# Routed layers of a four-layer gated cross-attention model: results gathered back tile by tile into five buffers, x stored by tile, one step fewer in each routed layer

## The diff under test

The gathering back runs as an unrolled loop over single tiles: two indirect DMAs a tile, straight from the index table, into five buffers of their own. ScalarE scales the first row by its gate; VectorE adds the scaled second row, then adds the sum to x. In the last layer the statistics are left out, and SyncE stores each tile of x as soon as it is complete; the closing block with one store is gone. The number of steps is (4096 + experts x 255) // 256, which is 23 and 31, and the loop over steps takes an odd number by one more unrolled step.

```diff
-    CT = HS
+    NBK = 5
-        cur_slot = sb("cur_slot", [P, 2, CT, 2], I32)
-        back = [t[:].rearrange("p w h d -> p (w h) d").rearrange("p (j u) d -> p j u d", j=2) for t in (g, o32)]
+        back = sb("back", [P, NBK, 2, D])
...
-            with engine.Fori(1, NS // 2 - 1) as i:
+            with engine.Fori(1, (NS - 2) // 2) as i:
                 step(i * 2, 0, False, False, False)
                 step(i * 2 + 1, 1, False, False, False)
-            for s in (NS - 2, NS - 1):
+            for s in range((NS - 2) // 2 * 2, NS):
                 step(s, s % 2, False, False, s == NS - 1)
...
# SyncE, after the last result is stored
+            if final:
+                for t in range(NT):
+                    sp.wait_ge(added, t + 1)
+                    sp.dma_start(env.out[t * P:(t + 1) * P, :], env.x[:, t, :]).then_inc(x_out, 16)
+                sp.wait_ge(x_out, 16 * NT)
...
# GpSimd
-            def fetch(i, v, reuse):
-                if reuse:
-                    pool.wait_ge(added, (2 * i + v - 1) * CT)
-                    pool.sem_inc(g_go, 1)
-                nc.gpsimd.tensor_copy(cur_slot[:, v, :, :], slot[:, bass.ds((2 * i + v) * CT, CT), :]
-                                      ).then_inc(slot_done, 1)
-                pool.wait_ge(slot_done, 2 * i + v + 1)
-                pool.sem_inc(g_go, 1)
-                for u in range(CT):
-                    for j in range(2):
-                        pool.indirect_dma_start(back[v][:, j, u, :], None, slots_out,
-                                                bass.IndirectOffsetOnAxis(cur_slot[:, v, u, j:j + 1], 0)
-                                                ).then_inc(back_in[v], 16)
-            for v in range(2):
-                fetch(0, v, False)
-            with pool.Fori(1, NT // (2 * CT)) as i:
-                for v in range(2):
-                    fetch(i, v, True)
+            for t in range(NT):
+                if t >= NBK:
+                    pool.wait_ge(added, t - NBK + 1)
+                for j in range(2):
+                    pool.indirect_dma_start(back[:, t % NBK, j, :], None, slots_out,
+                                            bass.IndirectOffsetOnAxis(slot[:, t, j:j + 1], 0)).then_inc(back_in[t % NBK], 16)
...
# ScalarE
+            for t in range(NT):
+                act.wait_ge(back_in[t % NBK], 32 * (t // NBK + 1))
+                nc.scalar.activation(back[:, t % NBK, 0, :], back[:, t % NBK, 0, :], ACT.Copy, scale=gates[:, t, 0:1]
+                                     ).then_inc(gated_done, 1)
...
# VectorE (before: in a loop over two sets of two tiles, a multiply, a multiply-add and an add of
# two tiles each, then the statistics of both)
+            for t in range(NT):
+                a, b = back[:, t % NBK, 0, :], back[:, t % NBK, 1, :]
+                dve.wait_ge(gated_done, t + 1)
+                nc.vector.scalar_tensor_tensor(out=a, in0=b, scalar=gates[:, t, 1:2], in1=a, op0=ALU.mult, op1=ALU.add
+                                               ).then_inc(summed, 1)
+                if t and not final:
+                    dve.wait_ge(added, t)
+                    nc.vector.bn_stats(out=env.stats[:, t - 1, :], in_=env.x[:, t - 1, :])
+                dve.wait_ge(summed, t + 1)
+                nc.vector.tensor_tensor(env.x[:, t, :], env.x[:, t, :], a, ALU.add).then_inc(added, 1)
+            if not final:
+                dve.wait_ge(added, NT)
+                nc.vector.bn_stats(out=env.stats[:, NT - 1, :], in_=env.x[:, NT - 1, :])
...
-        NS = 2 * T // SLOTS + n_exp
+        NS = (2 * T + n_exp * (SLOTS - 1)) // SLOTS
...
-        store_block(nc, env, out)
```

More of the change, by code:

```diff
@@ L696, in _, with routed_block @@
             expert(n_exp - 1, 1, False)
-def routed_block(nc, env, rows, slots_out, w_up, w_down, kind, inner, routing):
+def routed_block(nc, env, rows, slots_out, w_up, w_down, kind, inner, routing, final):
     gates, slot, step_expert, step_token = routing
@@ L735, in routed_block @@
         up_in, dn_in = ([sem(f"{n}{i}") for i in range(2)] for n in ("up_in", "dn_in"))
-        g_in, back_in = ([env.dma_sem(f"{n}{i}") for i in range(2)] for n in ("rows_in", "results_in"))
+        g_in, back_in = ([env.dma_sem(f"{n}{i}") for i in range(c)] for n, c in (("rows_in", 2), ("results_in", NBK)))
         up_hi, up_ready, dn_hi, dn_ready = sem("up_hi"), sem("up_split"), sem("dn_hi"), sem("dn_split")
@@ L741, in routed_block @@
         dn_done, o_done, stored, all_stored = sem("down_done"), sem("out_done"), [sem("out0"), sem("out1")], sem("stored")
-        slot_done, added = sem("slot_cur"), sem("x_added")
-        add_own, load_go = sem("add_dve"), sem("load_go")
+        gated_done, summed, added = sem("gated"), sem("pair_summed"), sem("x_added")
+        x_out, load_go = sem("x_out"), sem("load_go")
         block = ctx.enter_context(nc.Block())
@@ L798, in _ @@
             run_steps(sp, step)
-            store(NS - 1, 1)
-            sp.wait_ge(stored[0], 16 * (NS // 2 + 1))
-            sp.wait_ge(stored[1], 16 * (NS // 2 + 1))
+            store(NS - 1, (NS - 1) % 2)
+            for w in range(2):
+                sp.wait_ge(stored[w], 16 * ((NS + 1 - w) // 2 + 1))
             sp.sem_inc(all_stored, 1)
+            if final:
[3 more added lines that the diff above has]
+                sp.wait_ge(x_out, 16 * NT)
         @block.gpsimd
@@ L895, in _ @@
             run_steps(pe, step)
-            down(NS - 1, 1, False)
+            down(NS - 1, (NS - 1) % 2, False)
         @block.scalar
@@ L955, in _ @@
             run_steps(act, step)
-            results(NS - 1, 1)
+            results(NS - 1, (NS - 1) % 2)
+            for t in range(NT):
+                act.wait_ge(back_in[t % NBK], 32 * (t // NBK + 1))
+                nc.scalar.activation(back[:, t % NBK, 0, :], back[:, t % NBK, 0, :], ACT.Copy, scale=gates[:, t, 0:1]
+                                     ).then_inc(gated_done, 1)
         @block.vector
@@ L1048, in layer_ffn @@
         if index == 2:
-            routed_block(nc, env, rows, slots_out, [ins["w_gate"], ins["w_up"]], ins["w_down"], "silu", 352, routing)
+            routed_block(nc, env, rows, slots_out, [ins["w_gate"], ins["w_up"]], ins["w_down"], "silu", 352, routing, False)
         else:
             experts_block(nc, env, y_hi, y_lo, [ins["exp_up"]], ins["exp_down"], "gelu", shared, 256, coef)
-            routed_block(nc, env, rows, slots_out, [ins["exp_up"]], ins["exp_down"], "gelu", 256, routing)
+            routed_block(nc, env, rows, slots_out, [ins["exp_up"]], ins["exp_down"], "gelu", 256, routing, True)
 def attention_weights_block(nc, env, w, rope):
@@ L3357, in layer_xattn2 @@
     env.ssm.close()
[L3361 to L3369, removed]
 LAYERS = ("xattn0", "ffn0", "xattn1", "ffn1", "xattn2", "ffn2", "xattn3", "ffn3")
@@ L3377, in build_program @@
         env = Env(nc, stack, ins)
-        env.count = 0
+        env.count, env.out = 0, out
         nc.disable_value_cache = True
```

## What the kernel has to compute

```python
def _L2_ffn_ref(hidden_states, gate_w, w_gate, w_up, w_down):     # E = 8, K = 2, I = 352
    routing_weights = softmax(x @ gate_w.T)
    topk_w, topk_i = top_k(routing_weights, 2)
    topk_w = topk_w / sum(topk_w)
    for e in range(8):
        w_e = sum(where(topk_i == e, topk_w, 0.0))
        gated = silu(x @ w_gate[e]) * (x @ w_up[e])
        out = out + w_e[:, None] * (gated @ w_down[e])

def _L3_ffn_ref(x, Wsh_up, Wsh_down, Wrt_up, Wrt_down, W_router):  # 16 routed, 2 shared, inner 256
    shared_out = sum over 2 shared experts of gelu(x @ up) @ down
    probs = softmax(x @ W_router); top_v, top_i = top_k(probs, 2)
    gate = sum(one_hot(top_i) * top_v)
    routed_out = sum over 16 experts of (gelu(x @ up) * gate) @ down
    return shared_out + routed_out

x = x + tanh(g_ffn[2]) * _L2_ffn_ref(layernorm(x), ...)
x = x + tanh(g_xattn[3]) * _L3_xattn_ref(layernorm(x), ...)
x = x + tanh(g_ffn[3]) * _L3_ffn_ref(layernorm(x), ...)            # the kernel's output
```

## The kernel as it stood

| | before |
|---|---|
| time, median of 3 | 3334.16 us |
| time of the profiled execution | 3327.63 us |
| its span | 3325.9 us |
| TensorE busy | 2498.7 us (75%) |
| VectorE busy | 2242.1 us (67%) |
| ScalarE busy | 1598.4 us (48%) |
| GpSimd busy | 1141.2 us (34%) |
| HBM read, written | 210.34 MB, 93.32 MB |
| direct stores of results, issue to landing | 3.9 us, x56 |

### One profiled run, no edit

The page is one execution under the profiler, slowest core; times in us unless marked ns, Lnnn a source line. Parts: engine busy times, 40 slices in busy tenths (PEclk is TensorE's granted clock), DMA queues, the critical chain, the costliest instruction groups (busy, mean ns, idle before and its releaser), DMA issues. The chain is left out here.

```text
span 3325.9 us, 41954 instructions
## 1 busy us (share of the span) xinstructions
PE 2498.7 (75%) x14172; PEld 1202.5 (36%) x14172; DVE 2242.1 (67%) x3579; ACT 1598.4 (48%) x2260; POOL 1141.2 (34%) x822
## 2 busy tenths in 40 slices
PE   2987987899788726666654999639788888577990
PEld 1542332444343202222223777415222223334660
DVE  6665673454466989999975666565688884646664
ACT  2544554254334745555532556325466674124780
POOL 5765665020002246666641222256510000002434
PEclk9988999899899859989975999869799999688995
DMA  3641221110000000000003777436411201105995
GB/s 128 204 162 34 80 80 77 59 66 1 4 1 12 0 1 0 0 0 0 0 32 130 246 243 235 144 110 223 149 41 37 64 14 64 52 26 170 317 302 170
DMA packets 162835, 306.01 MB, mean 92 GB/s; under 512 B 33299, under 2 KB 80671, under 8 KB 160246
## 3 DMA queue, kind: packets, MB, share of 16 engines
q1 hardware_dynamic: 139462, 223.49, 19.4%
q0 software_dynamic: 23216, 80.49, 8.5%
HBM read 210.34 MB, written 93.32 MB: 91 GB/s over the span
## 5 line engine op out<-in xcount | busy, mean ns | idle before, releaser
L2054 DVE TENSOR_REDUCE ac_nmax<-ac_M 128x1 f32<-128x512 f32 (+1 forms) x768 | 497.1, 687 | 152.0 <-PE ac_M L1868 147.4
L2032 ACT ACTIVATE ac_PT<-ac_S 128x1024 f32<-128x1024 f32 x384 | 371.1, 1018 | 160.9 <-PE ac_S L1903 141.1
L3200 POOL TENSOR_TENSOR sc_hc<-sc_h,sc_cs 128x1024 f32<-128x1024 f32 x128 | 300.5, 2355 | 160.5 <-DVE sc_h L3315 96.4
L3315 DVE TENSOR_TENSOR_SCAN sc_h<-sc_dA,sc_dB 128x1024 f32<-128x1024 f32 x128 | 292.1, 2283 | 12.8 <-ACT sc_dA L3281 12.8
L3235 PE MATMUL sc_y<-sc_hc,ident 128*128 128x512 f32 x512 | 257.4, 630 | 18.8 <-DVE x_res L3331 16.5
L3281 ACT ACTIVATE sc_dA<-ss_delta,sc_A 128x511 f32<-128x511 f32 x256 | 166.0, 682 | 30.1 <-DVE sc_h L3315 29.5
L3213 PE MATMUL sc_b<-ss_bc,sc_sel 128*128 128x512 f16 x128 | 53.6, 418 | 157.6 <-DVE sc_dB L3307 126.1
L1868 PE MATMUL ac_M<-KT,QT 64*128 64x512 f16 (+1 forms) x384 | 140.4, 427 | 40.5 <-DVE ac_nmax L2054 23.8
L3307 DVE TENSOR_TENSOR sc_dB<-ss_du,sc_b 128x1024 f32<-128x1024 f32 x128 | 156.2, 1220 | 19.0 <-PE sc_b L3213 7.6
L814 POOL DMA_INDIRECT mo_g<-normalised,mo_cur x112 | 145.2, 1296 | 61.3 <-POOL mo_cur L810 44.2
L3286 ACT ACTIVATE sc_cs<-sc_c 128x512 f32<-128x512 f32 x128 | 76.2, 596 | 185.7 <-POOL sc_hc L3200 182.7
(11 more groups left out here) (521 smaller groups left out, 6083.9 us busy)
## 6 DMA issues: line engine op xcount, KB each, us to landing
slot_results<-mo_o SPq DMA_DIRECT2D x56, 512.0 KB, 3.9
mo_up<-in_w_gate SPq DMA_DIRECT2D x24, 704.0 KB, 5.4
mo_up<-in_w_up SPq DMA_DIRECT2D x24, 704.0 KB, 7.0
keys_t<-ap_kto SPq DMA_DIRECT2D x32, 512.0 KB, 2.7
queries_t<-ap_qto SPq DMA_DIRECT2D x32, 512.0 KB, 2.6
mo_up<-in_exp_up SPq DMA_DIRECT2D x32, 512.0 KB
mo_dn<-in_exp_down SPq DMA_DIRECT2D x32, 512.0 KB
mo_dn<-in_w_down SPq DMA_DIRECT2D x24, 512.0 KB
```

The source lines that it names most:

```text
L2032: nc.scalar.activation(PT[:, n % PTB, :, :], psS[:, 2 * (n % 2):2 * (n % 2) + 2, :], ACT.Exp, scale=SCALE / (SQK * SQK)).then_inc(exp_done, 1)
L2054: last = v.tensor_reduce(out[:, :, 0], sc[:, 0:MAIN], AX.X, ALU.max)
L3200: nc.gpsimd.tensor_tensor(hc[:, m % RC, :, :], h[:, m % RH, :, :], cs[:, m % 2, :].unsqueeze(1).to_broadcast([P, W, S]), ALU.mult).then_in ...
L3315: nc.vector.tensor_tensor_scan(h[:, m % RH, :, :].rearrange("p c s -> p (c s)"), dA[:, m % 2, :, :].rearrange("p c s -> p (c s)"), dB[:, m ...
```

## Measured

Faster: a run takes 1.7% less time than it did.

The kernel after takes 3276.21 us (median of 4 runs, 3273.64 to 3277.75), the kernel before 3333.48 us (4 runs, 3332.56 to 3334.47) on the same chip. The ratio is 0.9827, 95% interval 0.9812 to 0.9843: 57 us less. The profiled execution after took 3275.42 us with a span of 3273.7 us. The profiled execution before (3327.63 us) was 5.9 us quicker than the median before, so that the two traces differ by only 52.2 us.

A forecast was written before the change was run, and what follows sets the result against it. The prediction took the kernel as serial in blocks, so savings in the routed blocks count in full: 20 + 8 + 7 + 11 = 46 us from 3334.2, about 3287, slightly less for a smaller routing table; 3286 us predicted, between 3275 and 3298.

The forecast's parts named there:

- Fewer steps: Steps of layers 2 and 3: one less of each, 13.4 us and 6.6 us, costing in full, gives 20 us.
- The further unrolled step: Loop over steps: the extra unrolled step stalls on instruction loading, part of the slower case of about 3345 us.
- a way to a slower kernel: Gathers and steps: issues stretched to 2.3 us by VectorE work and stores, plus instruction loading, about 3345 us; slower 0.02.
- The final store: End of kernel: fifteen stores by tile hide behind the gathers, the last costs about 3.5 us; 11 us less.
- contention: Layer 3's gathers and stores together come near the DMA engines' full rate, so a few microseconds may return.
- Gathering back: Tails of layers 2 and 3: GpSimd's issues set the pace; 7 us less in layer 2, 8 in layer 3.
- the five buffers and the multiply on ScalarE: Gathering back: these only make sure that GpSimd's issue stays the limit; no size of their own.
- the pace of the gathers: Gathering back: without index copies and loop, 32 issues at 1.27 to 1.5 us take about 45 us, from about 49.

## Afterwards

### Why the prediction was right in direction and 10 us too high

I had forecast 3286 us, between 3275 and 3298, and faster with a chance of 0.96; the time is 3276.21 us, ratio 0.9827 (0.9812 to 0.9843), 57 us less where 48 were forecast. (The four terms of the forecast, 46 us off 3334.2, make 3288 and not the 3287 that I had written.)

The main cause is that the two exposed tails, in which the results are gathered back, got 21 to 24 us shorter together, because GpSimd's issues lost the gaps between their groups and were held back less by VectorE's work (mean issue 1.10 us before, 0.97 us after in layer 2); fewer steps (19 to 22 us) and the final store (8 to 10 us) are the others:

- **Fewer steps: 19 to 22 us, where I had forecast 20.** The kernel before with 23 and 31 steps and nothing else took 3314.09 us against 3336.09 (ratio 0.9932, 0.9916 to 0.9949); in its trace the steps take 19.4 us less. I had read 13.4 us for a layer 2 step from 98 matmuls at the clock of 1.00, and 6.6 us for a layer 3 step; the trace after shows 13.5 and 6.9 us less. The step count is static, so an unused step loads, multiplies and stores like any other. This step of the prediction was right. The further unrolled step, which I had named as a way to a slower kernel if it stalled, did not stall.
- **The final store: 8 to 10 us, where I had forecast 11.** With the one store put back at the end the kernel took 3285.97 us, 9 to 10 us more, of which 2.7 us are a longer gap ahead of the store than the kernel before has. The stretch from VectorE's end to the span's end fell from 14.6 to 3.4 us. That some of it would return by contention, a few microseconds, was right as well, though it was left out of the sum: with stores by tile, layer 3's tail is 3.2 us longer than without.
- **Gathering back: 12 to 13 us in layer 2 and 10 to 11 us in layer 3,** where I had forecast 7 and 8. (In layer 3, 1.2 us of it are the statistics left out.) This is the term that was mis-sized, and its mechanism was also wrong in part.

What I had said of the gathers was that 32 issues would take 1.27 to 1.5 us each, 45 us, because the index copies and the loop go, and that the five buffers and the multiply on ScalarE only make sure that the issues stay the limit. Measured, from the first issue to the last it is 39.4 us in layer 2 and 41.3 us in layer 3 (49.4 and 49.1 before), the low end of that range. Read from the traces, the 10.0 us that layer 2 saves there are 4.9 of gaps behind the index copies, 4.4 of shorter issues and 0.7 of one wait for buffers; the 7.8 us of layer 3 are 4.9, 2.1 and 0.7. But no edit of one side alone got them:

- With GpSimd's gathers unrolled and nothing else changed the kernel before did not move: 3331.67 against 3332.07 us, ratio 1.0 (0.999 to 1.0009). GpSimd then waited 1.3 us for a set of two tiles, three times in the two tails, and single issues grew to 2.6 us.
- With GpSimd's old gathering code kept in the kernel after (a loop, index copies, two tiles at a time), and ScalarE and VectorE working tile by tile, the time was 3294.86 us, ratio 0.9889 (0.9872 to 0.9905): 19 to 20 us more than the kernel after, 15.7 us of them in the two tails, although GpSimd never waited for a buffer. Of the 23.8 us that the tails lose between the run with fewer steps alone and the kernel after, this run has a third (8.1 us).
- With only the index copies kept, unrolled, it was 3279.27 us, and with only the first multiply back on VectorE 3277.52 us, both within the measurement of the kernel after. So the copies and the multiply, which I had named, were worth next to nothing each.

So the step that failed is the one on the pace of the gathers: taking out the index copies and the loop does not by itself shorten them, as longer issues take the gaps' place, and the five buffers and the multiply on ScalarE were not what secured the gain; VectorE's work on single tiles was needed, and the forecast gave it no part. I had expected VectorE's work to lengthen GpSimd's issues only as a way to a slower kernel (put at 3345 us; an estimate from its own terms, 64 issues of 2.3 us with gaps of 0.3, gives about 3370), and had not seen that it already did so in the kernel before, so that the change could take it away. That the forecast still lay in its range is in part luck, as a gain of 4 us a tail was credited to edits that alone give next to nothing.

What counts is the pairing: a GpSimd stream without long gaps, and a VectorE that works on single tiles with pauses between its operations. VectorE's multiply-add and add hold back an issue that starts while they run: in the traces with single-tile work, 73 of 81 such issues ended 0.81 to 0.85 us behind the end of the operation, where an undisturbed issue takes 0.95 us, and the other 8 had started within 0.08 us of its start. In the kernel before, two multiply-adds and two adds came end to end, 2.6 us in which an issue could be held, and the mean issue was 1.10 us (trace before, layer 3):

```profile
3274.98 1.41 DVE L1016 SCALAR_TENSOR_TENSOR mo_g<-mo_g,gates 128x512 f32<-128x512 f32 x2
3275.11 1.44 POOL L835 DMA_INDIRECT mo_o<-slot_results,mo_cur_slot  x1 [0.30 <-issue]
3276.31 1.29 DVE L1019 TENSOR_TENSOR x_res<-x_res,mo_g 128x512 f32 x2
3276.86 1.56 POOL L835 DMA_INDIRECT mo_o<-slot_results,mo_cur_slot  x1 [0.30 <-issue]
```

After, an issue mostly starts when a single operation is about to end, and the mean is 0.97 us in layer 2 and 1.03 us in layer 3. "SBUF — State Buffer" of the Trainium skill, section "Who interferes with whom", states that a VectorE instruction with two inputs in SBUF contends with a GpSimd instruction that reads SBUF, and infers that `tensor_tensor` does not stall a DMA issued by GpSimd, because generating its descriptors needs only the write interface. On the first the traces agree: an issue 0.15 us behind the start of a multiply-add of 0.75 us took 1.45 us. On the second they show that an indirect gather, which reads its indices from SBUF, is held by both the multiply-add and the add, up to 2.61 us, and for such a gather the measurement decides; whether its read of the indices or its descriptors were held, they do not tell. The hold goes one way here: a multiply-add that started 0.62 us into an issue took 0.75 us, as one with GpSimd idle did.

The sum of the medians, 57 us, is a little above the 53 us that the stretches of the two traces give, because the profiled execution of the kernel before was 5.9 us quicker than its median.

What stays open: how the 9.1 us that GpSimd's old code costs in the layer 2 tail divide between its gaps (0.7 us more for each group of four issues, 5 us) and the issues that it moves against VectorE's work (3.4 us) was read from the trace, not tried one at a time. Of the gap, 0.5 us stand where the code has a semaphore increment, in the loop and ahead of it alike; the increment was not taken out alone. Nor was VectorE's side taken apart: freeing single tiles, the spacing of its operations and its own unrolled loop came together. The number of buffers was not changed alone, but the trace after tells that the fifth is not needed: ahead of each tile's first issue, the add four tiles back had ended at least 2.4 us before in layer 2 and 1.1 us in layer 3. With three buffers that add would be the one three tiles back, which in layer 3 ended up to 1.6 us behind the start of the issue, so that GpSimd would have had to wait.

### What to carry to other kernels

Before giving a tail's length to the engine that sets its pace, ask which other engine its instructions overlap with: 32 indirect gathers took 39.4 us or 49.4 us on the same engine, and unrolling them gave nothing until VectorE also worked tile by tile. A producer and a consumer over a small ring are to be changed together; of the 24 us that both halves gave together, one alone gave about 0 and the other 8. Padding steps of a static loop and one large store at the end are exposed in full, and both can be priced from the trace before anything is built (20 us for the two steps and 11 us for the store; measured 19 to 22 and 8 to 10). A ring with more buffers than the trace needs buys nothing: four would have done here.

### What the runs showed of the hardware that I had not expected

- An indirect gather's issue on GpSimd takes 0.95 us when undisturbed. When it starts while a VectorE multiply-add or add of 128x512 float32 runs, it ends 0.81 to 0.85 us behind the end of that operation: 1.45 us when it starts 0.15 us behind the start of a multiply-add, and 2.61 us when it starts 0.83 us into two multiply-adds that two adds follow end to end. When it starts inside one of the statistics operations, which have one input, it takes 0.94 to 0.96 us.
- An index copy of 128x4 on GpSimd with its wait adds 0.17 us between two issues, and about 0.7 us where a semaphore increment stands behind the wait, in straight code and in the loop with register indices alike.
- Stores of x by tile beside the gathers brought the DMA engines to 262 GB/s at a busy share of 0.85, and with them the gathers' tail was 3.2 us longer; the store that they replace took 13 us alone, at 322 GB/s.
